# Second layer of sixteen experts on one core: from full f32 products to three f32r products of rounded parts, with the rounding spread over ScalarE, VectorE and GpSimd

### What is the reference?

```python
def _L0_ffn_ref(x, Wg, bg, W1, b1, W2, b2):
    B, S, D, H, E = (8, 512, 256, 1024, 16)
    xf = x.reshape(-1, d)                       # 4096 tokens, d = 256
    cap = -(-n_tok // n_exp)                    # 256
    score = jax.nn.softmax(xf @ Wg + bg, axis=-1)
    gate = jnp.max(score, axis=-1)
    idx = jnp.argmax(score, axis=-1)
    ...
    buf = jnp.zeros((n_exp, cap, d), x.dtype).at[idx, safe_pos].add(jnp.where(keep[:, None], xf, 0.0))
    h = jax.nn.relu(jnp.einsum('ecd,edh->ech', buf, W1) + b1[:, None, :])
    y = jnp.einsum('ech,ehd->ecd', h, W2) + b2[:, None, :]
    out = y[idx, safe_pos] * gate[:, None]
    out = jnp.where(keep[:, None], out, 0.0)
    return out.reshape(x.shape)
...
x = x + gb * _L0_ffn_ref(h, ...)
```

### What was edited?

The second layer becomes a sum of three f32r products as well: high hidden x high W2, high hidden x low W2, low hidden x high W2. For each expert there are therefore 48 f32r matmuls with 256 moving columns in place of 16 f32 ones, which the profile counts as 32.

ScalarE now applies bias and relu to the whole hidden layer, rounds it to f32r in two halves (`hhh`), and rounds W2 (`second_high`). VectorE forms the low part of the hidden layer in two halves (`hidden_low`) and no longer applies bias and relu. GpSimd forms the low part of W2 (`second_low`) over 128 x 2048 elements. Both low parts are written over the f32 values they come from. The rounded copies lie in rows of the modulation tensor that no one reads any more, and in room between tiles. ScalarE's order is changed too: it rounds W1 of e+2 ahead of the hidden layer of e+1, and W2 of e+1 comes last in the iteration. GpSimd takes the low part of W2 of e+1 ahead of its work on the rows of e.

Left out of the diff: the declarations of the four new semaphores, and the eight semaphores `hs_in` on the loads of one lot of rows, which become two, one for each four loads, with the waits to match.

```diff
@@ -283,7 +283,11 @@
 
 
         ident = sb("ident", [P, P])
-        modB = sb("modB", [P, B, 6, D])
+        modulations = ExitStack()
+        modB = sb("modB", [P, B, 6, D], stack=modulations)
+        modulations.close()
+        top[0] = place["modB"]
+        modBr = sb("modBr", [P, B, 6, D], F32R)
 
         logits_all = sb("logits", [P, NT + 1, NE])
         logits = logits_all[:, 1:NT + 1, :]
@@ -386,7 +390,11 @@
         gated.close()
         top[0] = below
         W1h = sb("W1h", [P, 2, NC, HID], F32R)
-        W2 = sb("W2", [P, NW, NM, D])
+        raw = ExitStack()
+        W2 = sb("W2", [P, NW, NM, D], stack=raw)
+        raw.close()
+        top[0] = place["W2"]
+        W2l = sb("W2l", [P, NW, NM, D], F32R)
         b1t = sb("b1t", [P, NW, NM])
         b2B = sb("b2B", [P, NW, D])
         assert top[0] <= place["hTh"]
@@ -395,7 +403,11 @@
         zB = hTl[:, :, :, :].bitcast(F32).rearrange("p a c t -> p (a c) t")
         sb("left_below_z", [P, (place["hTh"] - top[0]) // 4])
 
-        hh = sb("hh", [P, 2, NM, CAP])
+        results = ExitStack()
+        hh = sb("hh", [P, 2, NM, CAP], stack=results)
+        results.close()
+        top[0] = place["hh"]
+        hhl = sb("hhl", [P, 2, NM, CAP], F32R)
 
         assert place["hh"] == place["hTh"] and top[0] == place["hTl"]
         rows_sent = ExitStack()
@@ -415,10 +427,12 @@
         rows_left.close()
         past, top[0] = top[0], place["th"]
         W1l = sb("W1l", [P, 2, NC, HID], F32R)
-        sb("left_of_th", [P, (past - top[0]) // 4])
-        assert top[0] <= place["zs"]
+        assert top[0] <= past
+        hhhB = sb("hhhB", [P, NM, CAP], F32R)
+        assert top[0] <= place["xln"]
 
         sb("left_zs", [P, (place["xln"] - top[0]) // 4])
+        hhhA = sb("hhhA", [P, NM // 2, CAP], F32R)
         tok = sb("tok", [P, 2, 2], U32)
         tst = sb("tst", [P, 2, 6])
         tmv = sb("tmv", [P, 2, 2])
@@ -426,6 +440,10 @@
         trs = sb("trs", [P, 2])
 
         tT = zt[:, 0, 0:2 * NC, :]
+
+
+        hhh = [[hhhA[:, :, :], modBr[:, :, 4, :]], [hhhB[:, 0:NM // 2, :], hhhB[:, NM // 2:NM, :]]]
+        W2h = [modBr[:, 2 * n:2 * n + 2, 0:NM // 2, :] for n in range(2)]
 
 
         SC = [keep.enter_context(nc.psum_tensor(f"SC{h}", [P, S], F32)) for h in range(2)]
...
@@ -1021,14 +1043,17 @@
                     hidden(e + 1, j + (k + 1) // NW, (k + 1) % NW)
                 if not isinstance(e, int) or e + 2 < NE:
                     transpose_rows(e + 2, j + (k + 2) // NW, (k + 2) % NW)
-                pe.wait_ge(we_in[k], 48 * (j + 1))
                 pe.wait_ge(y_done, e + ONE)
-                for m in range(4):
-                    pe.wait_ge(hid_done[m], e + 1)
+                pe.wait_ge(hh_lo, 2 * (e + 1))
+                pe.wait_ge(w2_lo, e + 1)
                 for i in range(2):
+                    at = slice(i * P, (i + 1) * P)
                     for m in range(NM):
-                        last = pe.matmul(yps[k % 2][:, i * D:(i + 1) * D], hh[:, k % 2, m, i * P:(i + 1) * P], W2[:, k, m, :],
-                                         start=(m == 0), stop=(m == NM - 1))
+                        high, low = W2h[k % 2][:, m // (NM // 2), m % (NM // 2), :], W2l[:, k, m, :]
+                        x_high, x_low = hhh[k % 2][m // (NM // 2)][:, m % (NM // 2), at], hhl[:, k % 2, m, at]
+                        terms = ((x_high, high), (x_high, low), (x_low, high))
+                        for n, (x, w) in enumerate(terms):
+                            last = pe.matmul(yps[k % 2][:, i * D:(i + 1) * D], x, w, start=(m == 0 and n == 0), stop=(m == NM - 1 and n == 2))
                 last.then_inc(y_mm, 1)
 
             transpose_rows(0, 0, 0)
@@ -1156,23 +1181,37 @@
                 act.wait_ge(we_in[k], 48 * (j + 1))
                 if not isinstance(e, int) or e > 1:
                     act.wait_ge(y_mm, e - 1 + ONE)
-                for m in (0, 2):
+                for m in range(4):
                     act.wait_ge(hid_mm[m], e + 1)
                     for half in range(2):
                         last = act.activation(hh[:, k % 2, 2 * m + half, :], hid[m][:, half * CAP:(half + 1) * CAP], ACT.Relu,
                                               bias=b1t[:, k, 2 * m + half:2 * m + half + 1])
                     last.then_inc(hid_done[m], 1)
+                    if m % 2 == 1:
+                        act.wait_ge(hid_done[m], e + 1)
+                        act.activation(hhh[k % 2][m // 2], hh[:, k % 2, 2 * m - 2:2 * m + 2, :], ACT.Copy).then_inc(hh_hi, 1)
+
+            def second_high(e, j, k):
+                act.wait_ge(we_in[k], 48 * (j + 1))
+                if not isinstance(e, int) or e > 1:
+                    act.wait_ge(y_mm, e - 1 + ONE)
+                act.activation(W2h[k % 2], W2[:, k, :, :].rearrange("p (a m) d -> p a m d", a=2), ACT.Copy).then_inc(w2_hi, 1)
 
             def expert(j, k):
                 e = NW * j + k
+                if not isinstance(e, int) or e + 2 < NE:
+                    weights_high(e + 2, j + (k + 2) // NW, (k + 2) % NW)
                 if not isinstance(e, int) or e + 1 < NE:
                     hidden(e + 1, j + (k + 1) // NW, (k + 1) % NW)
                 if not isinstance(e, int) or e + 2 < NE:
                     rows(e + 2, (k + 2) % NW)
-                    weights_high(e + 2, j + (k + 2) // NW, (k + 2) % NW)
+                if not isinstance(e, int) or e + 1 < NE:
+                    second_high(e + 1, j + (k + 1) // NW, (k + 1) % NW)
 
             weights_high(0, 0, 0)
             weights_high(1, 0, 1)
+            act.wait_ge(tail_scattered, 16 * TPB)
+            second_high(0, 0, 0)
             rows(0, 0)
             rows(1, 1)
             hidden(0, 0, 0)
@@ -1645,28 +1684,25 @@
                 dve.tensor_tensor(bTl[:, k % 2, :, :], xbT[k % 2][:, :].rearrange("p (c t) -> p c t", c=NC),
                                   bTh[:, k % 2, :, :].bitcast(F32), ALU.subtract).then_inc(bT_low, 1)
 
-            def hidden(e, j, k):
-                dve.wait_ge(we_in[k], 48 * (j + 1))
-                if not isinstance(e, int) or e > 1:
-                    dve.wait_ge(y_mm, e - 1 + ONE)
-                for m in (1, 3):
-                    dve.wait_ge(hid_mm[m], e + 1)
-                    for half in range(2):
-                        last = dve.tensor_scalar(hh[:, k % 2, 2 * m + half, :], hid[m][:, half * CAP:(half + 1) * CAP],
-                                                 b1t[:, k, 2 * m + half:2 * m + half + 1], 0.0, ALU.add, ALU.max)
-                    last.then_inc(hid_done[m], 1)
+            def hidden_low(e, k, half):
+                ms = slice(half * NM // 2, (half + 1) * NM // 2)
+                dve.wait_ge(hh_hi, 2 * e + half + 1)
+                dve.tensor_tensor(hhl[:, k % 2, ms, :], hh[:, k % 2, ms, :], hhh[k % 2][half].bitcast(F32), ALU.subtract).then_inc(hh_lo, 1)
 
             FIN = 2 * B + 2
 
             def expert(j, k):
                 e = NW * j + k
                 if not isinstance(e, int) or e + 1 < NE:
-                    hidden(e + 1, j + (k + 1) // NW, (k + 1) % NW)
+                    hidden_low(e + 1, (k + 1) % NW, 0)
                 if not isinstance(e, int) or e + 2 < NE:
+                    weights_low(e + 2, (k + 2) % NW)
                     rows_low(e + 2, (k + 2) % NW)
-                    weights_low(e + 2, (k + 2) % NW)
+                if not isinstance(e, int) or e + 1 < NE:
+                    hidden_low(e + 1, (k + 1) % NW, 1)
 
                 dve.wait_ge(xb_in[k], 16 * (j + 1))
+                dve.wait_ge(we_in[k], 48 * (j + 1))
                 for b in range(B):
                     for i in range(2):
                         col = xb[:, k, i, GATE + b:GATE + b + 1]
@@ -1698,7 +1734,8 @@
             rows_low(0, 0)
             rows_low(1, 1)
             weights_low(1, 1)
-            hidden(0, 0, 0)
+            hidden_low(0, 0, 0)
+            hidden_low(0, 0, 1)
             run_experts(dve, expert)
 
         @block.gpsimd
...
@@ -1911,9 +1947,18 @@
 
             out_rows = out_d.rearrange("t p d -> (t p) d")
 
+            def second_low(e, k):
+
+                pool.wait_ge(w2_hi, e + 1)
+                settle(pool, pool_passed)
+                pool.tensor_tensor(W2l[:, k, :, :].rearrange("p (a m) d -> p a m d", a=2), W2[:, k, :, :].rearrange("p (a m) d -> p a m d", a=2),
+                                   W2h[k % 2].bitcast(F32), ALU.subtract).then_inc(w2_lo, 1)
+
             def expert(j, k):
 
                 e = NW * j + k
+                if not isinstance(e, int) or e + 1 < NE:
+                    second_low(e + 1, (k + 1) % NW)
                 pool.wait_ge(xb_in[k], 16 * (j + 1))
                 if not isinstance(e, int) or e > 1:
                     pool.wait_ge(out_done[k % 2], 32 * (NW // 2 * j + k // 2))
@@ -1926,6 +1971,7 @@
                     pool.indirect_dma_start(out_rows, bass.IndirectOffsetOnAxis(tok[:, k % 2, i:i + 1], 0), yb[:, k % 2, i, :], None,
```

(12 more changed lines are left out.)

### What does the profiler show before the change?

How to read it: one execution, slowest core, us unless ns; L and a number is a source line. 1 busy time by engine, 2 the same in 40 slices (tenths; PEclk the granted TensorE clock), 3 DMA queues, 4 the chain that set the end, 5 groups by cost and what they waited for, 6 DMA issues and landing times.

```text
span 1271.9 us, 23596 instructions
## 1 busy us (share of the span) xinstructions
PE 1191.4 (94%) x7522; PEld 850.6 (67%) x7522; DVE 863.9 (68%) x2158; ACT 599.8 (47%) x1419; POOL 342.6 (27%) x530
## 2 busy tenths in 40 slices
PE   5899999999999999999999999999998939999995
PEld 2556565566666666666666666666665839999994
DVE  6677777667676777677677666766666546777773
ACT  2465556555555555555555555555544023332320
POOL 3321221223232332323332322224334240211112
PEclk9899999999999999999999999999999959999998
DMA  4520212112221212222122222134425853675730
GB/s 154 205 110 26 108 70 80 37 51 71 71 75 58 74 58 75 71 74 77 62 71 67 67 68 89 62 100 159 135 105 203 299 186 125 211 254 196 246 123 19
DMA packets 100243, 139.66 MB, mean 110 GB/s; under 512 B 9916, under 2 KB 71486, under 8 KB 100032
## 3 DMA queue, kind: packets, MB, share of 16 engines
q1 hardware_dynamic: 91600, 113.55, 27.1%
q10 hardware_dynamic: 4464, 16.25, 3.1%
q0 software_dynamic: 4096, 8.82, 1.8%
HBM read 94.50 MB, written 48.00 MB: 112 GB/s over the span
## 4 chain that ended last, share of the span: by engine, by line
PE 75%; issue 9%; ACT 7%; DVE 5%; POOL 1%; DMA 1%; DVEq 0%; ACTq 0%; SPq 0%; POOLq 0%
PE SC L836 18%; PE Z L858 15%; PE Z L1030 9%; PE SC L1003 7%; PE XA L902 7%; ACT E L1071 7%; PE XA L808 6%; PE XB L808 4%; PE XB L818 3%; PE XA L818 3%; PE SC L772 1%; DVE V L1367 1%; DVE nm L1379 1%; DVE SC L1379 1%; PE Z L866 1%
## 5 line engine op out<-in xcount | busy, mean ns | idle before, releaser
L1071 ACT ACTIVATE E<-SC,nm 128x512 f32<-128x512 f32 (+7 forms) x512 | 375.0, 740 | 404.7 <-DVE nm L1379 404.7
L1379 DVE CUSTOM_DVE_ANT_0 SC<-SC,mask 128x512 f32<-128x512 f32 (+7 forms) x512 | 375.8, 786 | 155.5 <-PE SC L836 155.4
L836 PE MATMUL SC<-XQ,XK 64*128 64x512 f32 (+3 forms) x2304 | 265.7, 360 | 24.7 <-ACT E L1071 22.1
L858 PE MATMUL Z<-E,vs 128*64 128x512 f32 (+3 forms) x1536 | 270.6, 494 | 0.3 <-DVE vs L1355 0.3
L836 PEld LDWEIGHTS SC<-XQ,XK 64*128 64x128 f32 x2304 | 185.2, 186 | 114.7 <-issue 86.9
L858 PEld LDWEIGHTS Z<-E,vs 128*64 128x64 f32 x1536 | 100.3, 137 | 134.9 <-issue 120.0
L1030 PE MATMUL Z<-W,hh 128*128 128x256 f32 x512 | 113.2, 379 | 2.3 <-issue 2.3
L1030 PEld LDWEIGHTS Z<-W,hh 128*128 128x128 f32 x512 | 96.0, 190 | 15.1 <-issue 2.7
L1071 ACT ACTIVATION_READ_ACCUMULATOR E<-SC,nm 128x1 f32 x512 | 101.5, 198 | 0.0
L902 PE MATMUL XA<-woT,zt 128*128 128x256 f32 x384 | 89.3, 386 | 0.0
L1162 ACT ACTIVATE hh<-SC,b1t 128x256 f32<-128x256 f32 x64 | 26.9, 471 | 121.1 <-PE SC L1003 121.1
(11 more groups left out here) (251 smaller groups left out, 1989.2 us busy)
## 6 DMA issues: line engine op xcount, KB each, us to landing
W<-in_w SPq DMA_DIRECT2D x32, 1024.0 KB, 8.2
z_s<-zs ACTq DMA_DIRECT2D x31, 512.0 KB, 2.7
zt<-z_s SPq DMA_DIRECT2D x24, 512.0 KB, 3.8
W<-in_wqk SPq DMA_DIRECT2D x33, 257.0 KB, 2.7
slots_s<-zt SPq DMA_DIRECT2D x16, 520.0 KB, 4.0
xb<-slots_s SPq DMA_DIRECT2D x16, 520.0 KB, 3.7
Wv<-in_wv SPq DMA_DIRECT2D x17, 256.0 KB, 2.6
xln<-in_x SPq DMA_DIRECT2D x24, 128.0 KB, 2.5
```

What stands on the lines that cost most here:

```text
L836: last = pe.matmul(SC[h][:, at:at + z - a], XK[rows, ap, kp, lo:lo + P], XQ[rows, ap, qp, a:z], start=(t == 0), stop=(t == 2))
L858: last = pe.matmul(Z[DH * h:DH * h + DH, a:z], vs[:, kb, DH * h:DH * h + DH], E[:, h, EOFF[kb] + a - lo:EOFF[kb] + z - lo], start=(kb == 0 ...
L1071: act.activation(E[:, h, EOFF[kb]:EOFF[kb + 1]], SC[h][:, at:at + S - lo], ACT.Exp, bias=nm[:, h, kb:kb + 1], scale=-1.0, accum_out=rs[:, ...
L1379: dve.tensor_tensor_reduce(SC[h][:, at:at + S - lo], SC[h][:, at:at + S - lo], mask[:, 0:S - lo], 1.0, BIG, ALU.add, ALU.min, nm[:, h, kb: ...
```

### How long did it take before?

| | |
|---|---|
| time, median of 3 runs (range) | 1274.26 us (1273.39 to 1275.14) |
| span of the profiled execution | 1271.9 us |
| TensorE matmul (PE), busy over the span | 1191.4 us, 94% |
| TensorE weight load (PEld) | 850.6 us, 67% |
| VectorE (DVE) | 863.9 us, 68% |
| ScalarE (ACT) | 599.8 us, 47% |
| GpSimd (POOL) | 342.6 us, 27% |

### What was predicted before the run?

TensorE was taken to bound the expert part, its period falling from 13.10 to 11.94 us: 1274.3 - 18.6 + 3.8 = 1259.5, about 1260 us, range 1255 to 1269, with chance 0.92 of faster.

### What happened to the run time?

Slower: a run takes 2.3% more time than it did.

The kernel became slower: 1303.67 us (1301.94 to 1304.11) against 1273.83 us (1273.0 to 1275.14) for the kernel before beside it, a ratio of 1.023, 95% interval 1.0218 to 1.0243. The forecast was 1260 us.

The account below looks back on a forecast made before the run.

Parts of the forecast that it names:

- VectorE fits under TensorE with "some 10 us": Expert part: VectorE drops its half of the relus, gets about 2.3 us of low parts, and stays under TensorE's 11.94 us.
- 2 us of slack: Steady expert part: GpSimd ends W2's low part near 15.8 us after a hidden layer begins; TensorE wants it at 18.1.
- the second layer costs 5.75 us, 1.16 us less, and TensorE 11.94 us an expert: Expert part: new second layer priced like the hidden layer's 48 f32r matmuls, 5.75 us against 6.91; period 11.94 us.
- 18.6 us from the period less 3.8 at the end: Whole kernel: 18.6 us saved over sixteen experts, 3.8 us given back at the end, from 1274.3 to 1259.5 us.
- ScalarE, with 10.2 us an expert, keeps up: Expert part: ScalarE's roundings, relus and rows sum to about 10.2 us, so TensorE has no wait in the steady part.
- The way to no gain that the forecast named: Expert part: W1 rounded ahead of the relus, loaded late, makes TensorE wait over 1.2 us an expert; about 1278 us.
- the end gives back 3 to 4 us because W2's low part comes late: After the last hidden layer: TensorE ready at 11.5 us, W2's low part at about 15 us; 3 to 4 us lost.

### Why was the prediction wrong?

**The main cause.** The change puts a subtraction of two SBUF tensors, 4.66 us an expert, on GpSimd. While it runs, a VectorE operation with two SBUF inputs makes next to no progress: the low part of half a hidden layer took 6.08 us in place of 1.22. The period became 14.89 us, set by VectorE, where TensorE needs 11.87: 4.86 us of it is that waiting, and the 10.03 us that are left are VectorE's own work. With the subtraction moved to VectorE the period was 12.23 us, and 12.23 - 2.28 = 9.95 us is nearly the same figure. With that one operation taken away and all else kept, the kernel took 1255.75 us instead of 1303.67; with it moved to VectorE, 1265.28 us. The Trainium skill, "SBUF — State Buffer", section "Who interferes with whom", has the rule: a VectorE instruction with two SBUF inputs contends with a GpSimd instruction that reads SBUF, and not with one that only writes it. The trace agrees, with the end of the VectorE operation 1.10 us behind the end of GpSimd's. By the page's section "Summary: rules for kernel authors" the second to issue waits until the first finishes. In the kernel before with such an operation added, GpSimd's opened 0.87 us ahead and VectorE waited, as that says; in the kernel after, VectorE's record opens 0.34 us ahead of that of GpSimd's subtraction, while GpSimd's instruction before it was still open, and it was VectorE that waited. So which of the two came second is not settled by these records. Two more runs bear on the cause. The kernel before with one such GpSimd operation added an expert, for which no other engine waits, took 1285.32 us against 1272.86. The kernel after with memsets of nearly the same total length in the operation's place (73.6 against 74.5 us), which read nothing, took 1269.11 us.

**That VectorE fits under TensorE with "some 10 us": the step that failed.** The prediction gave VectorE some 10 us of work an expert beside TensorE's 11.94 and took it to be out of the way. The sum of its own durations was right, 10.0 us. The mistake was to add up each engine by itself and to check only that each sum is below TensorE's 11.94 us. GpSimd's 4.66 us were booked as work off the path, with 2 us of slack before TensorE needs its result. The slack was not what failed: the cost fell on an engine that was not waiting for the result at all. What was put at nothing is the hold of GpSimd's operation on VectorE; it measured 4.86 us an expert and made VectorE the engine that sets the period.

**That the second layer costs 5.75 us, 1.16 us less, and TensorE 11.94 us an expert: right.** Without the low part of W2, still with 48 products, the second layer took 5.63 to 5.73 us and the period was 11.87 us. That kernel's 1255.75 us are what the saving is worth when GpSimd's operation is not in its way: 17.2 us against 1272.9 of before beside it. The forecast had 18.6 us from the period less 3.8 at the end. The period gave 16 x (13.10 - 11.87) = 19.7 us, and part of that went at the end, where TensorE still stood 2.5 us for VectorE's finished rows and the last 48 products took 7.50 us in place of some 5.7, at a granted clock of 0.77.

**That ScalarE, with 10.2 us an expert, keeps up: right.** With GpSimd's operation gone, TensorE had no wait in the steady part. The way to no gain that the forecast named, ScalarE's rounding of W1 ahead of the relus with a late load, was not the cause. In the kernel after ScalarE did wait 61.9 us for W1, but loads start when the rows of an older expert are finished, and those were late because VectorE was; with VectorE free the wait was 11.5 us.

**That the end gives back 3 to 4 us because W2's low part comes late: not so.** In the kernel after, TensorE stood from 1275.7 to 1280.63 us before the last second layer, but the low part was done at 1276.26 us. It waited for the finished rows of expert 14, which VectorE completed at 1280.58 us after one of its gate rows had taken 5.6 us in place of 0.47, again beside GpSimd. The last 48 products then took 8.34 us where 5.63 to 5.73 is usual; after TensorE had been idle for 4.9 us the granted clock from 1281 to 1289 us was 0.69: about half of the products came 0.21 us apart, at the 1.2 GHz level, and the rest 0.12 us apart, at 2.4 GHz. A loss at the end is there without any low part of W2 too, as the 2.5 us above show, and the kernel before already stood 2.28 us at this place. Whether the low part would be the last to come with VectorE free was not tried.

### What carries over to other kernels?

Work moved to GpSimd is not off the path if it reads SBUF and VectorE runs operations with two SBUF inputs: add GpSimd's time to VectorE's, not beside it, and compare that sum with the engine that sets the period. Here 10.0 + 4.7 = 14.7 us against 11.9 would have warned before any run (14.89 was measured), and the same subtraction on VectorE itself, 2.28 us, is less than half the price. The sum is not the whole test: where it came to 13.3 us against TensorE's 13.10, in the kernel before with such an operation added, the period still grew to 13.91, because the operation that was held up was one that TensorE waits for. So look also at which VectorE operation the GpSimd one falls on. A VectorE operation that takes several times its usual length in a timeline is the sign, and a group's mean can hide it: the gate rows with two tensor inputs rose only from 0.478 to 0.525 us in the mean, with one of 5.6 us among them. Look at what GpSimd does in those microseconds.

### What did the runs show of the hardware that was not expected?

- The hold lasts for about the whole of GpSimd's operation. Of 74.5 us of GpSimd's low parts, 72.0 us turned up as waiting on VectorE. A VectorE TENSOR_SCALAR from SBUF to SBUF, with one tensor input, is held by such an operation too: one took 4.73 us in place of 0.34.
- What GpSimd does decides which VectorE operations are held. Beside memsets, which read nothing, the operations with two SBUF inputs kept their length (1.22 and 0.47 us), but a TENSOR_SCALAR of 128 x 256 from SBUF to SBUF rose from 0.35 to 1.48 us in the mean. The Trainium skill, "SBUF — State Buffer", section "Who interferes with whom", has `tensor_scalar` among the forms that can take the shared pair of ports; the trace agrees.
- The hold goes the other way as well. In the kernel after without W2's low part GpSimd's small cast of 128 x 2 took 1.05 us in the mean, against 0.21 us in the kernel before. One of these casts was open from 1156.30 to 1157.72 us, and VectorE's low part of W1, a subtraction of two SBUF tensors, ran from 1155.39 to 1157.67. GpSimd had room for it, so it cost nothing there.
- The same subtraction of 128 x 2048 takes 4.66 us on GpSimd and 2.28 us on VectorE. With one tensor as both inputs it took 3.63 us on GpSimd (1141.97 to 1145.60 us in the kernel before with the added operation).
